# State-space block: halves transposed by DMA, own convolution tap on ScalarE, small projection in another PSUM bank, scan sums in batch-then-time order

## The diff under test

The preparation has a new order and new places; what is computed is the same.

- The transposes leave PE: SP issues one DMA transpose per group and channel tile (128 x 1024 float16), from x16 straight into a block of 128 columns of Xtm, tiles in the order 2, 3, 0, 1, each when its low half is there. `high(g)` waits for the transposes of the group before (g = 1, 2); group 3 has its own x16 in the memory of xpad.
- The own tap is made by ACT from PSUM (`own_tap`, four instructions, Identity with bias and scale), ahead of DVE's twelve others.
- The small projection goes into bank 4 (psD), which it shares with the z projection; B, C and dt go into banks 0 and 1 (psABC).
- The low halves: groups 0 and 1 by DVE, all four tiles, after the x product of the next group; groups 2 and 3 by POOL (tiles 0 and 1) and DVE (tiles 2 and 3, within the step sizes).
- PE's list: project(0,0), project(0,1), project(1,0); then for each g: dbl(g), project(g+1,1), project(g+2,0).
- In the scan the sums' rows are ordered by batch, then time: LC's row is 33 wide instead of 40, `own_c` writes every fourth element, and `gate` takes runs of four neighbouring times.

The diff without declarations:

```diff
+            x16_first = sbs("x16", [P, KD, TB, 2, 8 * GB], F16)
+            x16_last = xpad[:, :, :, :].rearrange("p k b t -> p (k b t)").bitcast(F16)[:, 0:KD * TB * P]
+            x16_last = x16_last.rearrange("p (k c h n) -> p k c h n", k=KD, c=TB, h=2)
+            x_in_done = sem("x_in_done")
...
+            psD = bank(psum, 4)[0:XR, 0:GT]
+            psABC = psum[:, 0:3 * NG * T]
+            def x16(g):
+                return x16_last if g == NG - 1 else x16_first[:, :, :, :, :]
...
+                for g in range(NG):
+                    for k in (2, 3, 0, 1):
+                        sp.wait_ge(x_lo[k // 2], 2 * g + k % 2 + 1)
+                        sp.dma_start_transpose(Xtm[:, g * TB:(g + 1) * TB, k * P:(k + 1) * P],
+                                               x16(g)[:, k].rearrange("p c h n -> p (c h n)")).then_inc(x_turned[g % 2], 16)
+                for v in x_turned:
+                    sp.wait_ge(v, 64 * (NG // 2))
             def low(engine, g, tiles):
                 engine.wait_ge(x_hi, g + 1)
                 for k in tiles:
-                    v = x16[:, k, :, :, :].rearrange("p c h (b t) -> p h b c t", b=GB)
-                    ins = engine.tensor_tensor(v[:, 1], xs[g % 2][:, k, :].rearrange("p (b c t) -> p b c t", b=GB, c=TB),
-                                               v[:, 0], ALU.subtract)
-                ins.then_inc(x_lo, 1)
+                    v = x16(g)[:, k].rearrange("p c h (b t) -> p h b c t", b=GB)
+                    engine.tensor_tensor(v[:, 1], xs[g % 2][:, k, :].rearrange("p (b c t) -> p b c t", b=GB, c=TB),
+                                         v[:, 0], ALU.subtract).then_inc(x_lo[k // 2], 1)
...
                     if m == 0 and g:
                         pe.wait_ge(x_copied, g)
-                    if m == 0 and g >= 2:
-                        pe.wait_ge(xtm_kept, 4 * (g - 1))
+                        pe.wait_ge(tapped, KD * g)
                     if m == 1 and g:
                         pe.wait_ge(zs_done, g)
                     for k in (2, 3, 0, 1):
-                        if m == 0 and g >= 2 and k == 0:
-                            pe.wait_ge(xd_kept, g - 1)
+                        if m == 1 and g and k == 0:
+                            pe.wait_ge(xd_kept, g)
                         for half in range(2):
                             ins = pe.matmul(bank(psum, 4 * m + k),
                                             Win[:, half, (4 * m + k) * P:(4 * m + k + 1) * P],
                                             xT[:, half, g * GT:(g + 1) * GT], start=(half == 0), stop=(half == 1))
-                    ins.then_inc(in_done, 1)
-                def turn(g, q):
...
+                    ins.then_inc((x_in_done, z_in_done)[m], 1)
                 def dbl(g):
-                    if g:
-                        pe.wait_ge(xd_kept, g)
+                    pe.wait_ge(xs_done, g + 1)
+                    pe.wait_ge(zs_done, g + 1)
                     for k in range(KD):
-                        ins = pe.matmul(psum[0:XR, 0:GT], Wx[:, k, :], xs[g % 2][:, k, :], start=(k == 0),
-                                        stop=(k == KD - 1))
+                        ins = pe.matmul(psD, Wx[:, k, :], xs[g % 2][:, k, :], start=(k == 0), stop=(k == KD - 1))
                     ins.then_inc(xd_done, 1)
                 def spread_dbl(part):
@@ -1203,30 +1201,28 @@
                         for b in range(GB):
                             lo = (GB - 1 - b) * DS
                             for h in range(2):
-                                ins = pe.matmul(psum[:, 2048 + q * NG * T + gs.start * T:2048 + q * NG * T + gs.stop * T],
+                                ins = pe.matmul(psABC[:, q * NG * T + gs.start * T:q * NG * T + gs.stop * T],
                                                 spread16[:, q, lo:lo + P], xd[:, h, gs, b, :],
                                                 start=(b == h == 0), stop=(b == GB - 1 and h == 1))
                     ins.then_inc(abc_done, 1)
                 pe.wait_ge(ss_in, 128)
                 project(0, 0)
-                for g in range(NG + 1):
-                    if g < NG:
-                        project(g, 1)
-                    else:
+                project(0, 1)
+                project(1, 0)
+                for g in range(NG):
+                    dbl(g)
+                    if g + 1 < NG:
+                        project(g + 1, 1)
+                    if g + 2 < NG:
+                        project(g + 2, 0)
+                    if g == NG - 2:
                         pe.wait_ge(xd_kept, NG - 1)
-                        pe.wait_ge(zs_done, NG)
                         pe.wait_ge(spread_set, 1)
+                        pe.wait_ge(x_copied, NG)
+                        pe.wait_ge(tapped, KD * NG)
                         spread_dbl(0)
-                    if g:
-                        pe.wait_ge(x_copied, min(g + 1, NG))
-                        for q in range(3):
-                            turn(g - 1, q)
-                        dbl(g - 1)
-                        turn(g - 1, 3)
-                    if g + 1 < NG:
-                        project(g + 1, 0)
...
                 def copy_x(g):
-                    act.wait_ge(in_done, 2 * g + 1)
+                    act.wait_ge(x_in_done, g + 1)
                     if g:
-                        act.wait_ge(taps, 16 * g)
+                        act.wait_ge(taps, 12 * g)
                     act.activation(xpad[:, :, :, DC - 1:],
                                    psum[:, 0:2048].rearrange("p (k b t) -> p k b t", k=KD, b=GB),
                                    ACT.Copy).then_inc(x_copied, 1)
+                def own_tap(g):
+                    if g:
+                        act.wait_ge(xs_done, g)
+                    for k in range(KD):
+                        act.activation(xc[:, k, :], bank(psum, k), ACT.Identity, bias=cb[:, k:k + 1],
+                                       scale=cw[:, k, DC - 1:DC]).then_inc(tapped, 1)
+                def high(g):
+                    act.wait_ge(xs_done, g + 1)
+                    if 0 < g < NG - 1:
+                        act.wait_ge(x_turned[(g - 1) % 2], 64 * ((g - 1) // 2 + 1))
+                    for k in range(KD):
+                        ins = act.activation(x16(g)[:, k, :, 0, :].rearrange("p c (b t) -> p b c t", b=GB),
+                                             xs[g % 2][:, k, :].rearrange("p (b c t) -> p b c t", b=GB, c=TB), ACT.Copy)
+                    ins.then_inc(x_hi, 1)
+                def small_high(g):
+                    act.wait_ge(xd_done, g + 1)
+                    act.activation(xd[:, 0, g, :, :].rearrange("p b t -> p (b t)"), psD, ACT.Copy).then_inc(xd_hi, 1)
+                def scaled(g, tiles):
+                    for k in tiles:
+                        act.activation(xD[:, k, g * GT:(g + 1) * GT], xs[g % 2][:, k, :], ACT.Copy, scale=Dp[:, k:k + 1])
...
                 copy_x(0)
+                own_tap(0)
                 act.activation(spread16[:, :, :], spread[:, :, :], ACT.Copy).then_inc(spread_set, 1)
-                for g in range(NG + 1):
-                    if g < NG:
-                        act.wait_ge(in_done, 2 * g + 2)
-                        act.activation(zs[:, :, g * GT:(g + 1) * GT], psum[:, 2048:].rearrange("p (k n) -> p k n", k=KD),
-                                       ACT.Sigmoid).then_inc(z_sig, 1)
-                    if g == NG:
-                        act.activation(eA[:, :], eA[:, :], ACT.Exp).then_inc(ea_ready, 1)
-                        copy_abc(0)
-                        dt_exponential(0)
+                for g in range(NG):
                     if g:
...
-                    if g < NG:
-                        act.wait_ge(taps, 16 * g + 16)
-                        if g >= 2:
-                            act.wait_ge(xd_done, g - 1)
-                            act.wait_ge(x_lo, 2 * g - 2)
-                        act.activation(xs[g % 2][:, :, :], xc[:, :, :], ACT.Sigmoid).then_inc(x_sig, 1)
+                        small_high(g - 1)
+                        high(g - 1)
+                        scaled(g - 1, range(KD))
+                    act.wait_ge(z_in_done, g + 1)
+                    act.activation(zs[:, :, g * GT:(g + 1) * GT], psum[:, 2048:].rearrange("p (k n) -> p k n", k=KD),
+                                   ACT.Sigmoid).then_inc(z_sig, 1)
+                    act.wait_ge(taps, 12 * g + 12)
+                    if g >= 2:
+                        act.wait_ge(xd_done, g - 1)
+                        for v in x_lo:
+                            act.wait_ge(v, 2 * (g - 1))
+                    act.activation(xs[g % 2][:, :, :], xc[:, :, :], ACT.Sigmoid).then_inc(x_sig, 1)
                     if g + 1 < NG:
                         copy_x(g + 1)
-                    if g < NG:
-                        act.wait_ge(xs_done, g + 1)
-                        for k in range(KD):
```

(88 more changed lines are left out.)

15 lines of the change are left out of this document (3 added, 12 removed).

## What the kernel has to compute

```
xz = layernorm(x) @ W_in.T ; x_proj, z = split(xz)            # 512 channels each
x_conv = silu(conv_b + sum_k xp[:, k:k+l, :] * conv_w[:, k])   # 4 taps along time
x_dbl = x_conv @ W_xproj.T                                     # B and C (16 states), dt
dt = clip(softplus(x_dbl[..., -1]), 0.001, 0.1)
h = clip(exp(dt*A) * h + clip(dt*B) * x_t, -100, 100)          # 64 steps, one after another
y_t = sum over the 16 states of h * C_t
out = (y * silu(z) + x_conv * D_param) @ W_out.T
```

## Baseline

| | |
|---|---|
| median of 3 runs | 2577.49 us (2576.71 to 2578.41) |
| profiled execution | 2577.34 us, span 2575.5 us, mean granted clock 0.989 |
| attention | 0 to 1904.9 us |
| preparation of the scan | 1904.9 to 2020.1 us |
| scan, output and the experts' gate | 2020.1 to about 2262 us |
| experts | to 2575.5 us |

### One profiled run, no edit

How to read it: one execution, slowest core, us unless ns; L and a number is a source line. 1 busy time by engine, 2 the same in 40 slices (tenths; PEclk the granted TensorE clock), 3 DMA queues, 4 the chain that set the end, 5 groups by cost and what they waited for, 6 DMA issues and landing times. The chain is left out here.

```text
span 2575.5 us, 60164 instructions
## 1 busy us (share of the span) xinstructions
PE 2423.5 (94%) x23732; PEld 1515.2 (59%) x23732; DVE 1755.4 (68%) x3203; ACT 1199.8 (47%) x2485; POOL 1834.5 (71%) x1643
## 2 busy tenths in 40 slices
PE   5999999999999999999999999999987788889998
PEld 3666666666666666666666666666543222356555
DVE  5666666666666666666666666666657799866775
ACT  3344444444444444444444444443336788545554
POOL 4878787877878787877878787778611588765552
PEclk9999999999999999999999999999999899999999
DMA  7899998999999998999999999999950000056664
GB/s 202 177 183 190 187 188 178 200 174 187 187 182 190 186 186 180 194 182 185 190 185 188 179 198 173 189 183 192 180 123 1 21 1 1 1 118 119 124 120 88
DMA packets 1134139, 393.45 MB, mean 153 GB/s; under 512 B 1052288, under 2 KB 1104192, under 8 KB 1133728
## 3 DMA queue, kind: packets, MB, share of 16 engines
q1 hardware_dynamic: 1133856, 389.59, 75.9%
HBM read 125.22 MB, written 4.19 MB: 50 GB/s over the span
## 5 line engine op out<-in xcount | busy, mean ns | idle before, releaser
L607 PE MATMUL psum<-yN,hT 128*128 128x384 f16 x3072 | 775.6, 327 | 14.6 <-DMA lT<-xT 11.0
L608 PE MATMUL psum<-yN,lT 128*128 128x192 f16 x3072 | 754.0, 246 | 0.0
L591 PE MATMUL psum<-yT,Q 128*128 128x512 f16 (+2 forms) x4096 | 743.3, 334 | 0.0
L591 PEld LDWEIGHTS psum<-yT,Q 128*128 128x128 f16 x4096 | 377.0, 97 | 373.6 <-issue 86.4
L897 DVE TENSOR_REDUCE mx<-psum 128x1 f32<-128x801 f32 (+1 forms) x512 | 500.4, 987 | 81.5 <-PE psum L591 71.5
L547 POOL TENSOR_TENSOR pl<-prob,ph 128x1601 f16<-128x1601 f32 x128 | 414.1, 3235 | 185.1 <-DVE ph L906 153.3
L547 POOL TENSOR_TENSOR xT<-xT 128x1601 f16<-128x1601 f32 x128 | 413.3, 3229 | 159.4 <-DVE xT L906 114.4
L770 ACT ACTIVATE xT<-psum,nb 128x1601 f32<-128x1601 f32 x128 | 204.4, 1597 | 498.2 <-DVE nb L899 491.9
L770 ACT ACTIVATE prob<-psum,nb 128x1601 f32<-128x1601 f32 x128 | 204.5, 1597 | 495.0 <-DVE nb L899 495.0
L607 PEld LDWEIGHTS psum<-yN,hT 128*128 128x128 f16 x3072 | 300.8, 98 | 207.1 <-issue 18.1
L608 PEld LDWEIGHTS psum<-yN,lT 128*128 128x128 f16 x3072 | 301.0, 98 | 6.3
(11 more groups left out here) (206 smaller groups left out, 3525.0 us busy)
## 6 DMA issues: line engine op xcount, KB each, us to landing
stage<-in_ctxN SPq DMA_DIRECT2D x96, 384.0 KB
wnat<-in_WF SPq DMA_DIRECT2D x31, 512.0 KB, 4.9
stage<-in_ctxT SPq DMA_DIRECT2D x32, 400.5 KB
stage<-in_ctxT SPq DMA_DIRECT2D x64, 200.2 KB
stage<-in_ctxT SPq DMA_DIRECT2D x32, 400.0 KB
stage<-in_ctxT SPq DMA_DIRECT2D x64, 200.0 KB
OT<-Oh SPq DMA_TRANSPOSE x256, 2.9
stage<-in_ctxR SPq DMA_DIRECT2D x64, 48.8 KB
```

The costliest lines, as they stand in the source:

```text
L591: ins = pe.matmul(psS[:, lo:hi], Q[p % 2][:, q, b, tt * P:(tt + 1) * P], yT[b][:, y, lo:hi], start=False, stop=(n == 3))
L607: pe.matmul(psO[:, 0:2 * CTX], hT[G % 2][:, n, :], yN[b][:, n, :], start=(n == 0), stop=False)
L608: pe.matmul(psO[:, 0:CTX], lT[G % 2][:, n, :], yN[b][:, n, 0:CTX], start=False, stop=False)
```

## Timing with the edit

The edit saved 0.9% of the run time.

The changed kernel takes 2555.82 us against 2577.95 (median of 4 runs each; three of those before are the ones behind the 2577.49), a ratio of 0.991 (95% interval 0.9894 to 0.9927), or 22.1 us less. Run again beside the experiments it took 2552.85 us against 2575.63, a ratio of 0.9911 (0.9897 to 0.9925), or 22.8 us less. Forecast was 2554.6, in 2546 to 2568.

What follows compares the result with a forecast made beforehand. The preparation was taken as a loop of waits with no engine at its limit, the scan as bound by DVE. 2577.4 - 15.4 (preparation) - 7.4 (scan) = 2554.6 us, range 2546 to 2568.

Steps and rivals of the forecast that it cites:

- The loop of the preparation: Preparation up to the last x product: done at 1986.9 instead of 1998.8, so -11.9 us.
- tail: Preparation behind the last x product: 16.5 us instead of 21.0, so -4.5 us.
- charge of 1.0 for the clock: Preparation: 1 us added for PE's clock, which falls to 0.84 between projection pairs, with gaps of 3 and 4 us left.
- the scan: Scan stage: -8.5 for gates, +0.3 for POOL's through, +1.0 for own_c, -0.2 for LC's memset, sum -7.4 us.
- The mechanism: Signs of right: x products about 17, 20, 20 us apart; ACT idle 3 to 5 us before high(1), high(2); gate 0.65 to 0.75.
- The gate: Scan, on DVE: 0.69 us instead of 1.33, pitch from 1.26 to 0.65, 14 gates, 8.5 us saved.
- The rule on 16-byte lines: Scan, on DVE: the gate's runs of four floats free of penalty, own_c's writes all pay, 2.1 us; sum 2555.7 by it.
- own_c: Scan, on DVE: writing every fourth float costs 0 to 2.1 us for 13 of them; 1.0 taken.
- The buffer chain: Preparation, batches 1 to 2 and 2 to 3: one x16 makes high wait for four transposes, 20.4 us against PE's 17.5.
- the rival of slow transposes: Preparation: DMA transposes into Xtm's column block slower than 1.42 us; 2570 at 2.66 us each, 2591 at 4; chance 0.08.
- that of the free buffer: Preparation: transposes hide, PE sets 17.5 us per batch, 5.8 us more off, total 2549; chance 0.13.
- First group: Preparation, first batch: own taps move from DVE to ACT, x product done at 1929.05 instead of 1930.14, -1.1 us.

Runs made afterwards that it cites:

- the other execution of the same preparation: The kernel before with the scan part of the change alone, its preparation code untouched; ratio 0.9969 to the kernel before, -8.0 us.

## Review

### Why the prediction was right

**The two stages.** The loop of the preparation (up to the last x product) was to gain 11.9 us and gained 12.5 between the traces, its tail 4.5 less a charge of 1.0 for the clock and gained 3.7, and the scan 7.4 and gained 8.9. The terms below say why. The mechanism stood as forecast: x products 17.1, 20.1 and 20.1 us apart, ScalarE waiting 3.6 and 3.1 us for the DMA ahead of `high`, the gate at 0.68, the updates almost without idle time.

**What was luck.** That the total came out within 1.2 us of the forecast is in part luck. Between the traces the two stages gained 25.1 us where I had 22.8, and attention and the experts, whose code is the same, took 2.7 and 0.8 us more, which I had at nothing. The parts alone, by the medians, gave 13.7 us where I had 15.4 and 8.0 where I had 7.4, so the misses have opposite signs. And the forecast leans on a trace of before with a preparation of 115.2 us; the other execution of the same preparation took 112.3.

**The gate.** Forecast 0.69, measured 0.68, and 0.60 from its start to the next update's, which had been 1.24 in the mean of 14 (I had taken the 1.26 of one row). That is 14 times 0.64, 9.0 us, where I had 8.5. Of this 0.9 came back as idle time before the updates, mostly on ScalarE's states (1.1 of the 2.2 us), where I had 0.3; from first to last update the trace shows 206.1 -> 198.0, 8.1. The rule on 16-byte lines (the Trainium skill, "SBUF — State Buffer", "Door 1: The DMA port swizzle") held for the gate's runs of four floats: full rate, 683 ns like the row of its size (0.69).

**own_c.** I charged 1.0 us, for 13 of them; 14 stand between the first and the last update, and next to nothing was paid. The duration grew by 0.11 us and the pitch by 0.01. By the same rule of the Trainium skill each of its writes was to pay: its duration agrees, its pitch does not. This is the largest term by which the scan gained 8.9 instead of 7.4. The gate behind the last sums gave another 0.6 (16.2 to 15.6 us from the last update to the experts' gate), which I had taken as hidden.

**The buffer chain.** Forecast 20.4 us a group, measured 20.1; without it PE's pace, forecast 17.5, measured 17.2. The transposes behaved as the pair of the earlier trace rows, 1.3 us an issue and 3.4 to landing, though they write a 128-wide block of Xtm; the rival of slow transposes is dead. So is that of the free buffer: the products came 17.2 us apart only with a second one.

**First group.** Forecast -1.1, measured -1.1 from the first copy of x to the x product (13.99 to 12.86 us), and 1.1 when undone.

**The tail.** From the start of the last x product to the scan, forecast 16.5 + 2.3 + 0.2 = 19.0, measured 19.9. POOL's low halves lay over two small steps of DVE (1.13 and 1.19 us for 0.36 each) rather than over DVE's own low halves, 0.6 more net. The last spread at the low clock held ABC: DVE waited 0.87 us where the sum left 0.15 for it, 0.7 more. The other steps came out 0.4 shorter than summed.

**PE's clock.** It fell as feared, to 5.40 us for a small projection, but behind a gap on a result that nobody yet needed. I charged 1 us here; shown are 0.8, in the last spread. What I didn't see is that the kernel before can pay more for it. Its transposes and small projection behind each gap stand on its chain: where they were slow, the x product waited 2.02 us for ScalarE's sigmoid, where they were fast 0.41. Hence the 3 us between its two preparations.

### What to carry to other kernels

Find the engine whose idle time is near zero. For what stands between its main instructions, price the pitch (from its start to the next one's start), not the duration. Where a transfer takes over an engine's copy, its source buffer becomes part of the loop: write down the chain from the last write of the buffer to its next, and compare it with the busiest engine's work per round. If it is longer, a second buffer in memory that has just come free takes the chain away, and a better order of issue only shortens it (5.9 us here against 2.5, by the distances of the x products). And time a stage in more than one execution before its clock goes into a forecast.

### What was not expected of the hardware

Eleven traces of the two kernels and the variants enter the preparation at 1902.2 to 1908.8 us although the attention code is the same in all; the changed kernel alone at 1907.6 and 1902.7, the kernel before at 1904.9. So the 2.7 us between the first two traces are scatter, not the edit's doing. Nor does a comparison by stage remove all of it: in the eight traces with the new preparation and the own tap on ScalarE the first x product comes 21.8 to 23.2 us after the stage's start. From the first copy of x on all eight take 12.9 us, so the difference lies ahead of that copy, in PE's first projection.

An own_c of 128 elements at a stride of 16 bytes costs 0.21 us up to the next update. A second one straight behind it costs another 0.22 while POOL is idle, and 0.65 while a clip of POOL runs.
